# The second superblock's keys by masks and DMAs, and another order of the opening, in a conditioned transformer block

## The chip, the cores and the metric

The kernel runs on one NeuronCore of a Trainium2 chip. The metric is the device time of one execution in microseconds. The profile shows five engines: PE (TensorE, matmuls), DVE (VectorE), ACT (ScalarE), POOL (GpSimd) and SP (SyncE, which only issues DMAs here); ACT issues some DMAs as well.

## What is computed

A block of a diffusion transformer on x of 128 batches of 32 tokens with 128 features: 16 heads of 8 features, a hidden width of 512, all in float32. Six vectors per batch come from the condition.

```python
ada = (c @ W_ada + b_ada)[:, None, :]
shift1, scale1, gate1, shift2, scale2, gate2 = jnp.split(ada, 6, axis=-1)
h = _layernorm(x) * (1.0 + scale1) + shift1
Q = (h @ Wq + bq).reshape(B, N, NHEAD, HEAD_DIM)      # K, V alike
scores = jnp.einsum('bqhd,bkhd->bhqk', Q, K) / np.sqrt(HEAD_DIM)
attn = jax.nn.softmax(scores, axis=-1)
attn_out = jnp.einsum('bhqk,bkhd->bqhd', attn, V).reshape(B, N, D_MODEL)
x = x + gate1 * (attn_out @ Wo + bo)
h = _layernorm(x) * (1.0 + scale2) + shift2
return x + gate2 * (jax.nn.gelu(h @ W1 + b1, approximate=False) @ W2 + b2)
```

## The kernel before

The 4096 tokens are cut into NS = 8 superblocks of T = 512 (16 batches); unit u is superblock u in the attention part and superblock u − 8 in the feed-forward part. A superblock is two pairs, so pair n belongs to superblock n // 2. Each engine has one program in a fixed, handwritten order, and semaphores join them: nothing is scheduled by a tool, an instruction that waits holds up all that stands behind it on its engine.

Per superblock t: DVE takes statistics of x (`stats_in`, `finish_stats`), POOL raises the variance to −1/2 (`rstd_units`) and normalises in two steps (`normalize`: subtract the mean, multiply by rstd). PE transposes the result into ps_x (`xn_transposes`), DVE multiplies it by 1 + scale (`scale_h`), POOL adds the shift (`shift`). From the third superblock on, ACT and POOL split h into a high and a low part (`high_of_h`, `low_of_h`), from which PE makes K, Q and V in three matmuls each (`project_k`, `project_q`, `project_v`); the first two superblocks use single float32 matmuls (`product`).

The score product of a batch (`scores(n)`, L395) takes kexp, in which the 16 heads of K stand in 8 slots of 512 columns with zeros around them. For t >= 2 it is made in this way: ACT masks K twice into kTm (`mask_k`, L651), and SP copies from there in eight DMAs of 64 KB (`expand_k`, L212); mask_k(t) waits until the copies of t − 1 have landed, since kTm is one tile. For the first two superblocks ACT (and DVE, for 4 slots) writes all slots itself, masked, by `place_k` (L642), 8 instructions for each half of 256 columns. V is spread by four DMAs (`expand_v`, L223).

Then DVE takes the maximum and subtracts it (`less_max`), ACT exponentiates (`exps`), PE transposes (`prob_transposes(n, 0)` and `(n, 1)`, L405), ACT copies (`take_probT`, L673), PE multiplies by V (`values(n)`, L419), and DVE normalises (`normalize_heads`). Output projection, gate and residual of superblock t − 1 and t − 2 are interleaved.

The loop `attend(t)`, t = 1 to 7, exists once per engine. On PE it runs: prob_transposes(2t−1, 0), xn_transposes(t+2), prob_transposes(2t−1, 1), project_q(t+1), values(2t−1), scores(2t+1), prob_transposes(2t, 0), attn_transposes(t−1), project_v(t+1), prob_transposes(2t, 1), project_k(t+2), out_project(t−1), values(2t), scores(2t+2). All that stands ahead of it is called the opening here. In the opening DVE takes the statistics of superblocks 0 to 5, in attend(1) those of 6 and 7. The four later conditions (gate1, shift2, scale2, gate2) are multiplied on PE into ps_b after the first probabilities' transposes and taken over by DVE.

## Time and profile before

| what | before |
|---|---|
| median of 3 runs | 178.67 us (176.56 to 178.87) |
| the profiled execution's own time | 177.03 us |
| span from its first to its last instruction | 175.2 us |
| PE, DVE, ACT, POOL busy, share of the span | 89%, 82%, 66%, 55% |
| mean granted TensorE clock, share of full | 0.99 |

The span is that of the profiled execution; 1.8 us of its time lie outside it. Busy shares are averages over stages: the opening (up to about 35 us), the rounds of attention (up to about 114 us) and the feed-forward part have limits of their own. The two levels of TensorE's clock are 1.2 and 2.4 GHz, and a granted clock of 0.50 in a row is the lower one.

### The profile page before, as it was taken

The numbers are of one execution on the slowest core, as the hardware profiler recorded it, in microseconds if no ns is written. First come the engines' busy times: TensorE is split into PE (matmuls) and PEld (weight loads), VectorE is DVE, ScalarE is ACT, GpSimd is POOL, SyncE is SP. The second block draws the span as 40 slices with busy tenths as digits, with TensorE's granted clock in tenths as the row PEclk, the third lists the DMA queues.
The fourth block names the chain that finished last, engine by engine and source line by source line (L and its number), as shares of the span: only waits on it lengthen the run. The fifth ranks groups of instructions, "written<-read, shape, count | busy, mean of one in ns | idle before, by whom it ended". The sixth has DMA issues, their size and how long they took to land.

```text
span 175.2 us, 5344 instructions
## 1 busy us (share of the span) xinstructions
PE 155.7 (89%) x2121; PEld 116.2 (66%) x2121; DVE 143.7 (82%) x325; ACT 115.6 (66%) x188; POOL 96.3 (55%) x99
## 2 busy tenths in 40 slices
PE   1488486889999999999999999999989989999992
PEld 0454255367777786867777877688758867888860
DVE  2798964799999989999999899967697839778763
ACT  2339279487858376665684644986957867988960
POOL 7339953618429856182390652893275988964100
PEclk9999997899999999999999999999999999999999
DMA  4940172036353452444615520000002202102212
GB/s 145 271 110 0 33 199 81 14 77 100 71 80 65 87 90 54 79 66 85 94 33 95 82 66 5 7 0 4 0 0 60 64 0 60 50 10 60 64 42 78
DMA packets 13286, 11.29 MB, mean 64 GB/s; under 512 B 1727, under 2 KB 11214, under 8 KB 13262
## 3 DMA queue, kind: packets, MB, share of 16 engines
q1 hardware_dynamic: 12126, 10.17, 26.8%
q10 hardware_dynamic: 1136, 0.79, 1.5%
q8 instruction: 17, 0.28, 0.7%
q14 instruction: 7, 0.06, 0.1%
HBM read 3.35 MB, written 2.10 MB: 31 GB/s over the span
## 4 chain that ended last, share of the span: by engine, by line
PE 70%; POOL 10%; DVE 6%; ACT 5%; issue 4%; DMA 2%; SPq 1%; POOLq 0%
PE ps_o L419 14%; PE ps_p L405 9%; PE ps_s L395 9%; PE ps_b L437 4%; PE ps_q L356 2%; PE ps_q L358 2%; PE ps_x L350 2%; PE ps_q L357 2%; POOL hT L292 2%; POOL xn L287 2%; ACT kexp L642 2%; PE ps_b L443 2%; PE ps_k L356 2%; POOL rstd L261 2%; PE ps_b L432 2%
## 5 line engine op out<-in xcount | busy, mean ns | idle before, releaser
L292 POOL TENSOR_TENSOR hT<-hT,adaT 128x512 f32<-128x512 f32 x15 | 18.4, 1225 | 41.1 <-DVE hT L788 41.1
L673 ACT ACTIVATE probT<-ps_p 128x512 f32<-128x512 f32 x32 | 19.2, 599 | 27.8 <-PE ps_p L405 27.8
L844 DVE TENSOR_TENSOR hid_lo<-hid,hid_hi 128x512 fp32r<-128x512 f32 x32 | 23.8, 746 | 9.7 <-ACT hid L699 9.6
L419 PEld LDWEIGHTS ps_o<-vexp,probT 128*32 128x32 f32 x1024 | 23.7, 111 | 11.5 <-issue 8.1
L419 PE MATMUL ps_o<-vexp,probT 128*32 128x36 f32 x1024 | 25.5, 200 | 2.7 <-ACT probT L673 2.7
L296 POOL TENSOR_TENSOR h_lo<-hT,h_hi 128x512 fp32r<-128x512 f32 x14 | 18.0, 1284 | 17.4 <-ACT h_hi L687 17.4
L804 DVE TENSOR_REDUCE smax<-ps_s 128x32 f32<-128x1024 f32 x16 | 19.6, 1223 | 2.5 <-PE ps_s L395 2.3
L405 PE MATMUL ps_p<-ident,prob 128*128 128x128 f32 x128 | 20.2, 280 | 0.8 <-ACT probT L673 0.7
L395 PE MATMUL ps_s<-kexp,qT 64*32 64x256 f32 x512 | 18.9, 408 | 1.7 <-DVE qT L933 1.7
L261 POOL TENSOR_TENSOR rstd<-var,minus_half 128x4 f32<-128x4 f32 (+1 forms) x17 | 17.0, 1005 | 5.8 <-DVE var L780 4.8
L405 PEld LDWEIGHTS ps_p<-ident,prob 128*128 128x128 f32 x128 | 14.1, 140 | 9.2 <-issue 7.5
L808 DVE TENSOR_TENSOR sdif<-ps_s,smax 128x1024 f32<-128x1024 f32 x16 | 19.6, 1224 | 0.6
L667 ACT ACTIVATE prob<-sdif 128x1024 f32<-128x1024 f32 x16 | 16.9, 1058 | 2.0 <-DVE sdif L808 2.0
L287 POOL TENSOR_TENSOR xn<-xn,rstd 128x512 f32<-128x512 f32 x15 | 17.1, 1141 | 1.2
L284 POOL TENSOR_TENSOR xn<-x_sb,mv 128x512 f32<-128x512 f32 x15 | 16.9, 1127 | 0.0
L768 DVE BATCH_NORM_STATS2 bn<-x_sb 128x6 f32<-128x128 f32 x64 | 14.3, 276 | 1.4 <-DMA x_sb<-in_x_dram 1.4
L687 ACT ACTIVATE h_hi<-hT 128x512 fp32r<-128x512 f32 x14 | 8.9, 638 | 8.5 <-POOL hT L292 8.4
L395 PEld LDWEIGHTS ps_s<-kexp,qT 64*32 64x32 f32 x512 | 8.2, 112 | 5.9 <-DVE qT L933 2.7
L698 ACT ACTIVATE hid_hi<-ps_s,biasT 128x512 fp32r<-128x512 f32 x16 | 11.0, 686 | 1.0 <-PE ps_s L358 0.8
L642 ACT ACTIVATE kexp<-ps_k,kbias,kmask 128x256 f32<-128x256 f32 x24 | 11.3, 607 | 0.0
L699 ACT ACTIVATE hid<-ps_s,biasT 128x512 f32<-128x512 f32 x16 | 11.0, 690 | 0.0
L788 DVE TENSOR_TENSOR hT<-ps_x,adaT 128x512 f32<-128x512 f32 x15 | 10.2, 680 | 1.0 <-PE ps_x L350 1.0
(157 smaller groups left out, 345.1 us busy)
## 6 DMA issues: line engine op xcount, KB each, us to landing
kexp<-kTm SPq DMA_DIRECT2D x48, 64.0 KB, 2.3
vexp<-vx SPq DMA_DIRECT2D x32, 72.0 KB, 2.0
x_sb<-in_x_dram SPq DMA_DIRECT2D x7, 256.0 KB, 5.2
out_dram<-x_sb SPq DMA_DIRECT2D x7, 256.0 KB, 2.3
w_sb<-in_L_cond_W_dram SPq DMA_DIRECT2D x2, 256.0 KB, 4.2
x_sb<-in_x_dram SPq DMA_DIRECT2D x2, 128.0 KB, 2.9
wada_sb<-in_L_cond_W_ada_dram ACTq DMA_DIRECT2D x1, 256.0 KB, 5.4
wada_sb<-in_L_cond_W_ada_dram ACTq DMA_DIRECT2D x1, 128.0 KB, 3.1
```

Of the source, the lines that this page charges most:

```text
L261: pool.tensor_tensor(rstd[:, c], var[:, c], minus_half[:, 0:c.stop - c.start], ALU.pow).then_inc(rstd_ready, 1)
L284: pool.tensor_tensor(xn3, x3, along_features(mv[:, c, 0]), ALU.subtract).then_inc(xn_sub, 1)
L287: pool.tensor_tensor(xn3, xn3, along_features(rstd[:, c]), ALU.mult).then_inc(xn_ready, 1)
L292: pool.tensor_tensor(h, h, ada(SHIFT2 if u >= NS else SHIFT1, u % NS), ALU.add).then_inc(h_ready, 1)
L296: pool.tensor_tensor(h_lo[u % 2][:, :], hT[u % 2][:, :], h_hi[u % 2][:, :], ALU.subtract).then_inc(hlo_ready, 1)
L395: last = nc.tensor.matmul(ps_s[b * N:(b + 1) * N, o:o + HR * N], qT[p][rows, q], kexp[p][rows, :, q], start=True, stop=True)
L405: last = nc.tensor.transpose(ps_p[:, g * P:(g + 1) * P], prob[n % 2][:, o:o + P], ident[:, :])
L419: last = nc.tensor.matmul(ps_o[b * N:(b + 1) * N, o:o + Q4 * VW], probT[n % 2][:, j, g * P + b * N:g * P + (b + 1) * N], vexp[p][:, :, ((n ...
L673: nc.scalar.activation(probT[n % 2][:, j, :], ps_p[:, :], ACT.Copy).then_inc(probT_ready, 1)
L804: nc.vector.tensor_reduce(smax[n % 2][:, :], heads, axis=AX.X, op=ALU.max).then_inc(max_ready, 1)
L808: nc.vector.tensor_tensor(pair_heads(sdif[n % 2]), heads, smax[n % 2][:, :].unsqueeze(2).to_broadcast([P, 2 * H, N]), ALU.subtract).then_i ...
L844: nc.vector.tensor_tensor(hid_lo[:, c, :], hid[:, c, :], hid_hi[:, c, :], ALU.subtract).then_inc(hid_lo_ready, 1)
```

## The change

- K of the second superblock goes the way of the later ones: `mask_k(1)` on ACT and `expand_k(1)` on SP, in place of 16 `place_k` instructions. The slots that the DMAs leave alone are zeroed first, 2 by DVE, 1 by POOL, 5 by ACT.
- The bias rows' tiles are no longer cleared, their rows are loaded ahead of x(1), and V's row goes to the second set, which PE transposes into ps_o in the opening.
- The second half of the first h is copied by ACT and finished by POOL; ACT also adds the bias to q's second half and to q of superblock 1. DVE writes 3 slots of kexp(0), ACT 5.
- PE multiplies the four later conditions ahead of K of superblock 1, and ACT takes them over in attend(1). `scores(2)` stands ahead of `values(0)`. V of superblock 1 goes to ps_k. `project_k(2)` and the output bias move into attend(1).
- On ACT mask_k(2) now stands after exps(2).
- In attend(1) to attend(3) scale_h goes to ACT (copy) and POOL (multiply), for h of superblocks 3, 4 and 5. The statistics of superblocks 4 to 7 are taken in attend(1) (4 and 5), attend(2) (6) and attend(3) (7).

The core of the diff:

```diff
@@ SP @@
-            load_x(1)
-            sp.wait_ge(rows_zero, 2)
             load_row(0, b_ada, ADA_B, 6)
             load_row(0, bk, K_B, 1)
             load_row(0, bq, Q_B, 1)
-            load_row(0, bv, V_B, 1)
+            load_x(1)
+            load_row(1, bv, 0, 1)
+            load_row(1, bo, 1, 1)
+            load_row(1, b2, 2, 1)
+            load_row(1, b1, 3, FC)
             load_x(2)
             load_x(3)
...
             def expand_k(t):
                 p = t % 2
-                sp.wait_ge(k_ready, t - 1)
-                sp.wait_ge(s_ps, 2 * t - 2)
+                sp.wait_ge(k_ready, t)
+                if t > 1:
+                    sp.wait_ge(s_ps, 2 * t - 2)
+                else:
+                    sp.wait_ge(kexp_zero, 5)
...
             expand_v(0)
+            expand_k(1)
             load_x(6)
@@ POOL @@
+            pool.memset(kexp[1][:, 4, :], 0.0).then_inc(kexp_zero, 1)
...
             def shift(u):
                 h = per_batch(hT[u % 2][:, :])
+                if u in COPIED:
+                    pool.wait_ge(h_raw, u - 2)
+                    pool.tensor_tensor(h, h, ada(SCALE1, u), ALU.mult).then_inc(h_scaled, 1)
                 pool.wait_ge(h_scaled, u)
...
+            pool.wait_ge(wk_in, 16)
+            split_weights(0, wk_lo, wk_sb, wk_hi)
+            pool.wait_ge(wq_in, 16)
+            split_weights(1, wq_lo, wq_sb, wq_hi)
...
+            second_h()
+            rstd_units(1)
+            normalize(1)
+            pool.wait_ge(wv_ready, 1)
+            split_weights(2, wv_lo, wv_sb, wv_hi)
             rstd_units(2)
-            normalize(2)
+            less_mean(2)
             shift(1)
+            times_rstd(2)
             pool.memset(vexp[1][:, :, :, :], 0.0).then_inc(vexp_zero, 1)
+            rstd_units(3)
+            less_mean(3)
...
-                if t < 3:
-                    rstd_units(*((3,), (4, 5), (6, 7))[t])
-                else:
-                    rstd_units(t + 5)
-                normalize(t + 3)
-                if t == NS - 1:
-                    rstd_units(t + 6)
+                if t > 0:
+                    rstd_units(STATS_ORDER[t + 2 if t < 3 else 2 * t - 1 if t < 5 else t + 4])
+                    normalize(t + 3)
+                if t in (3, 4, NS - 1):
+                    rstd_units(STATS_ORDER[2 * t if t < 5 else t + 5])
@@ PE @@
             def scores(n):
...
+                if t and n % 2 == 0:
+                    if t > 1:
+                        pe.wait_ge(q_ready, t - 1)
                     pe.wait_ge(kexp_in[p], kexp_count(t))
...
             def attend(t):
...
                 prob_transposes(n - 1, 1)
+                if t == 1:
+                    project_k(2)
+                    out_bias()
                 if t + 1 < NS:
                     project_q(t + 1)
@@ ACT @@
+            def take_conditions():
+                act.wait_ge(ada_ps, 2)
+                act.wait_ge(scale2_ready, 1)
+                for r in (GATE1, SHIFT2, SCALE2, GATE2):
+                    bias = scale2_bias[:, :] if r == SCALE2 else biasT[:, ADA_B + r:ADA_B + r + 1]
+                    last = nc.scalar.activation(adaT[:, r, :], ps_b[:, (r - GATE1) * B:(r - GATE1 + 1) * B],
+                                                ACT.Identity, bias=bias)
+                last.then_inc(ada_ready, 1)
+
+            def copy_h(u):
+                act.wait_ge(xnT_ps, u)
+                if u == 3:
+                    act.wait_ge(v_ps, 2)
+                else:
+                    act.wait_ge(hlo_ready, u - 3)
+                nc.scalar.activation(hT[u % 2][:, :], ps_x[:, :], ACT.Copy).then_inc(h_raw, 1)
...
+            clear_k(slice(2, 4))
             act.wait_ge(nmr_ready, 1)
...
+            clear_k(slice(5, 6))
+            act.wait_ge(xnT0_ps, 2)
+            nc.scalar.activation(hT[0][:, SECOND], ps_p[:, 0:HALF], ACT.Copy).then_inc(h0b_raw, 1)
             act.wait_ge(kbias_ready, 2)
-            act.wait_ge(k0_ps, 2)
-            place_k(0, range(HR // 2, HR), ps_s[:, 0:HALF], FIRST)
+            act.wait_ge(k0_ps, 1)
+            place_k(0, range(K0_DVE, HR), ps_s[:, 0:HALF], FIRST)
             act.wait_ge(k0_ps, 3)
             place_k(0, range(HR), ps_k[:, 0:HALF], SECOND)
+            act.wait_ge(q0_ps, 2)
+            early_q(qT[0][:, SECOND], ps_b[:, 0:HALF])
+            clear_k(slice(6, 8))
             exps(0)
+            mask_k(1)
             take_probT(0, 0)
-            act.wait_ge(k_ps, 1)
-            place_k(1, range(HR), ps_k[:, FIRST], FIRST)
+            act.wait_ge(q_ps, 1)
+            early_q(qT[1][:, :], ps_q[:, :])
             take_probT(0, 1)
             exps(1)
             high_of_h(2)
-            place_k(1, range(HR), ps_k[:, SECOND], SECOND)
 
             def attend(t):
                 n = 2 * t
                 take_probT(n - 1, 0)
                 if t == 1:
+                    take_conditions()
+                take_probT(n - 1, 1)
+                if t + 2 in COPIED:
+                    copy_h(t + 2)
+                exps(n)
+                if t == 1:
                     mask_k(2)
-                take_probT(n - 1, 1)
-                exps(n)
@@ DVE @@
+            nc.vector.memset(kexp[1][:, 0:2, :], 0.0).then_inc(kexp_zero, 1)
...
             def attend(t):
                 n = 2 * t
                 less_max(n)
                 if t > 1:
                     add_attention(t - 2)
-                scale_h(t + 2)
                 if t == 1:
-                    stats_in(6)
-                    finish_stats(6)
+                    v_blocks(1)
+                    normalize_heads(0)
+                if t + 2 not in COPIED:
+                    scale_h(t + 2)
+                if t < 4:
+                    stats_in((4, 6, 7)[t - 1])
+                    finish_stats((4, 6, 7)[t - 1])
...
                 normalize_heads(n - 1)
+                if t == 1:
+                    out_bias()
...
                 if t == 1:
-                    stats_in(7)
-                    finish_stats(7)
+                    stats_in(5)
+                    finish_stats(5)
```

PE before, from the second half of the first scores on (kexp1 and hT1 belong to superblock 1; 32x256 x16 is a score product, 32x36 x32 one by V):

```order
L395 MATMUL ps_s<-kexp0,qT0 32x256 x16
L478 MATMUL ps_k<-hT1,wk_sb 128x512
L405 MATMUL ps_p<-ident,prob0 128x128 x4
L478 MATMUL ps_q<-hT1,wq_sb 128x512
L350 MATMUL ps_x<-ident,xn0 128x128 x4
L405 MATMUL ps_p<-ident,prob0 128x128 x4
L481 MATMUL ps_b<-condT,wada_sb 128x128 x4
L419 MATMUL ps_o<-vexp0,probT0 32x36 x32
L395 MATMUL ps_s<-kexp1,qT1 32x256 x16
L478 MATMUL ps_q<-hT1,wv_sb 128x512
```

The same stretch of PE's program in the changed code:

```order
L532 MATMUL ps_b<-condT,wada_sb 128x128 x4
L529 MATMUL ps_k<-hT1,wk_sb 128x512
L446 MATMUL ps_s<-kexp0,qT0 32x256 x16
L456 MATMUL ps_p<-ident,prob0 128x128 x4
L529 MATMUL ps_q<-hT1,wq_sb 128x512
L456 MATMUL ps_p<-ident,prob0 128x128 x4
L395 MATMUL ps_x<-ident,xn0 128x128 x4
L446 MATMUL ps_s<-kexp1,qT1 32x256 x16
L470 MATMUL ps_o<-vexp0,probT0 32x36 x32
L529 MATMUL ps_k<-hT1,wv_sb 128x512
```

The conditions moved from behind the transposes to ahead of the K product, and the score product on kexp1 changed places with the product by V.

ACT before, from the end of the opening into attend(1), which begins with the first probT1:

```order
L642 ACTIVATE kexp1<-ps_k,kbias,kmask 128x256 x8
L673 ACTIVATE probT0<-ps_p 128x512
L667 ACTIVATE prob1<-sdif1 128x1024
L687 ACTIVATE h_hi0<-hT0 128x512
L642 ACTIVATE kexp1<-ps_k,kbias,kmask 128x256 x8
L673 ACTIVATE probT1<-ps_p 128x512
L651 ACTIVATE kTm<-ps_k,kbias2,kmask2 128x512 x2
L673 ACTIVATE probT1<-ps_p 128x512
L667 ACTIVATE prob0<-sdif0 128x1024
```

ACT in the changed code, from the same h_hi0 on:

```order
L766 ACTIVATE h_hi0<-hT0 128x512
L752 ACTIVATE probT1<-ps_p 128x512
L722 ACTIVATE adaT<-ps_b,biasT 128x128 x2
L722 ACTIVATE adaT<-ps_b,scale2_bias 128x128
L722 ACTIVATE adaT<-ps_b,biasT 128x128
L752 ACTIVATE probT1<-ps_p 128x512
L732 ACTIVATE hT1<-ps_x 128x512
L746 ACTIVATE prob0<-sdif0 128x1024
L710 ACTIVATE kTm<-ps_k,kbias2,kmask2 128x512 x2
```

The writes of kexp1 are gone, and the masking of the third superblock's K (kTm) stands behind the conditions, the second copy, the copy of h and the exponential.

## Rows read from the trace of the kernel before

**Rows 1.** Windows: busy us (instructions) of PE, PEld, DVE, ACT, POOL; clock; DMA
```profile
25.40:27.70 2.30, 0.03 (x1) 0.02 (x1) 2.01 (x12) 2.30 (x6) 0.78 (x1) 1.00 0.84 231
28.70:29.60 0.90, 0.90 (x35) 0.82 (x35) 0.00 (x0) 0.90 (x3) 0.49 (x1) 0.50 0.07 18
56.00:67.60 11.60, 11.60 (x233) 8.75 (x233) 10.80 (x21) 7.27 (x12) 8.97 (x9) 1.00 0.42 75
```

**Rows 2.** The chain that ended last: start us, us, what
```profile
3.30 3.12 DMA bias_rows<-in_L_cond_bv_dram
...
44.35 1.50 PE ps_o L419 x64
45.86 1.02 PE ps_s L395 x32
```

**Rows 3.** Timeline, PE, opening: start us, us, line op out<-in xcount [idle before <-releaser]
```profile
9.51 2.05 PE L478 MATMUL ps_s<-hT,wk_sb 128*128 128x256 f32 x4 [0.86 <-DVE hT L918]
...
13.82 1.64 PE L395 MATMUL ps_s<-kexp,qT 64*32 64x256 f32 x32 [0.56 <-DVE qT L933]
...
21.24 1.13 PE L478 MATMUL ps_k<-hT,wk_sb 128*128 128x512 f32 x2 [1.63 <-POOL hT L292]
...
24.38 1.06 PE L481 MATMUL ps_b<-condT,wada_sb 128*128 128x128 f32 x8
27.71 1.89 PE L419 MATMUL ps_o<-vexp,probT 128*32 128x36 f32 x64 [2.28 <-ACT probT L673]
29.53 1.96 PE L395 MATMUL ps_s<-kexp,qT 64*32 64x256 f32 x32
...
32.69 0.27 PE L535 MATMUL ps_b<-ident,bias_rows 128*128 128x128 f32 x1
...
34.80 0.60 PE L405 MATMUL ps_p<-ident,prob 128*128 128x128 f32 x4
```

**Rows 4.** Timeline, PE, attend(1) and attend(2)
```profile
45.79 1.09 PE L395 MATMUL ps_s<-kexp,qT 64*32 64x256 f32 x32
...
48.25 0.63 PE L405 MATMUL ps_p<-ident,prob 128*128 128x128 f32 x4
...
52.58 0.60 PE L432 MATMUL ps_b<-ident,attn 128*128 128x128 f32 x4
```

**Rows 5.** Timeline, DVE, attend(1) and attend(2)
```profile
38.72 0.86 DVE L768 BATCH_NORM_STATS2 bn<-x_sb 128x6 f32<-128x128 f32 x4
...
40.12 0.35 DVE L818 RECIPROCAL rsum<-ps_o 128x32 f32<-128x32 f32 x1
...
51.70 0.42 DVE L822 TENSOR_TENSOR attn<-ps_o,rsum 128x256 f32<-128x256 f32 x1
```

**Rows 6.** Timeline, ACT, opening to attend(2)
```profile
13.47 3.76 ACT L642 ACTIVATE kexp<-ps_k,kbias,kmask 128x256 f32<-128x256 f32 x8
18.10 1.06 ACT L667 ACTIVATE prob<-sdif 128x1024 f32<-128x1024 f32 x1 [0.87 <-DVE sdif L808]
...
35.92 1.44 ACT L651 ACTIVATE kTm<-ps_k,kbias,kmask 128x512 f32<-128x512 f32 x2
...
44.32 1.45 ACT L651 ACTIVATE kTm<-ps_k,kbias,kmask 128x512 f32<-128x512 f32 x2
...
47.51 0.60 ACT L673 ACTIVATE probT<-ps_p 128x512 f32<-128x512 f32 x1 [0.70 <-PE ps_p L405]
```

**Rows 7.** Timeline, POOL, normalize of the second superblock
```profile
13.74 1.04 POOL L287 TENSOR_TENSOR xn<-xn,rstd 128x512 f32<-128x512 f32 x1
```

**Rows 8.** Timeline, SP's issues of the expansions
```profile
19.71 2.50 SPq L223 DMA_DIRECT2D vexp<-vx  x4
...
37.39 5.12 SPq L212 DMA_DIRECT2D kexp<-kTm  x8
...
47.35 5.97 SPq L212 DMA_DIRECT2D kexp<-kTm  x8
```

**Rows 9.** The instructions of tile kexp: from issue to landing
```profile
DMA to landing us min/median/max: 2.3/2.3/3.5
```

262 lines of the change are left out of this document (143 added, 119 removed).

## The prediction

> **What bounds the kernel now.** I read the busy time by stage first. In a full round of the attention loop (56.0 to 67.6 us) PE is busy for all 11.60 us; DVE follows at 10.80. In the opening it is otherwise: from 25.4 to 27.7 us PE does next to nothing [rows 1]. So the end of the kernel moves one for one with the moment at which the rounds come to run at PE's pace, and a change to the opening is worth what it moves that moment, unless it slows a round. The chain of work that ended last gives the first link of the opening, a bias row's DMA that takes 3.12 us to land [rows 2].
>
> The timeline of PE gives the marks of the opening: K of the first superblock at 9.51, scores(0) at 13.82, K of the second superblock at 21.24, values(0) at 27.71, scores(2) at 29.53, and at 34.80 the transposes that open attend(1) [rows 3]. A mark further on is scores(4) at 45.79, the first score product on keys that came by DMA [rows 4].
>
> **What the changed code does to these marks.** I lay out each engine's instructions in their new order, each at the later of its predecessor's end and its last wait. On PE, DVE and ACT a following instruction starts some 0.1 us before the end shown for one; a hop between engines costs about 0.04.
>
> *Head.* SP no longer waits for cleared rows and issues the rows of ADA, K and Q ahead of x(1), without V's. The last goes out at 2.5 instead of 3.30 [rows 2] and lands 0.8 earlier. Conditions and the first half of h follow, so K's products start at 8.7 instead of 9.51. The copy for ACT goes first (9.76), the one for DVE is there at 10.7, K of the second half at 12.46. DVE writes 3 slots instead of 4, at the 0.47 us that ACT needs for one (3.76 for 8 [rows 6]), then q: 12.6. scores(0) starts at 12.65, not 13.82.
>
> *K of the second superblock.* ACT writes the 8 slots of the second half in 3.76 us [rows 6], 12.5 to 16.2, and then q's second half, to 16.7. PE's four conditions now stand ahead of the K product and use the bank of that q, so they start at 16.75 and take 1.06 [rows 3]; the K product starts at 17.75. Its h is ready at 17.5: var(1) at 10.4, then on POOL a power, a subtraction and a product, some 1.04 each [rows 7], the split of V's weights, the power and the subtraction of unit 2, and the shift. So 17.75 instead of 21.24, and K is done at 18.9. At this point the gain is 3.5 us.
>
> *From there to scores(2).* Before, ACT wrote kexp(1) itself, twice 8 slots. Now it masks K into kTm (1.44 us [rows 6]), to 20.35. SP has just ended the four issues of V (2.50 us [rows 8], from 17.95 to 20.45) and issues the eight of K. The nearest row is that of the next superblock: 5.12 us for eight [rows 8], so the last begins 4.55 after the first, and lands 2.3 later [rows 9]. That is 27.35. The zeroing of the rest (ACT 5 slots of 512 columns, DVE 2, POOL 1) lies in idle time: DVE and POOL wait for the first x then, ACT for nmr and, for the last two slots, in most of the 0.87 us that it idled ahead of the first exp [rows 6]. Without that cover two slots cost about one exp, 1.06 us. scores(2) stands in PE's queue right behind the transposes of superblock 2, which end at 21.9. PE idles from 21.9 to 27.35, with values(0) queued behind the wait.
>
> *The clock.* Before, PE idled from 25.4 to 27.7, and in the row of 28.70 to 29.60 its granted clock is 0.50, the 1.2 GHz level [rows 1]. values(0), scores(2) and the V product took 4.98 us together, 27.71 to 32.69 [rows 3]. The idle stretch is now more than twice as long, so I take the clock as low from the first of the three and add 0.3, since values(0) had its first microsecond at the full clock: 5.3. attend(1) opens at T = 32.65, for 34.80. At the full clock the three would take 1.50 and 1.02 (as from 44.35 on [rows 2]) and about 0.9, 3.4 in all, T = 30.75. The Trainium skill's page "TensorE: Matmul & The Clock Gate", section "HAM oscillation — how this bites in real kernels", says in general that a long enough wait for data lets the array fall back to the slow clock, so that the next burst starts cold. By that rule T is 32.65; were it not to hold here, 30.75. The trace agrees: after 2.3 us of idleness the clock was 0.50.
>
> *attend(1) on ACT.* In this step I see the gain go. Before, mask_k(2) came right behind the first probT copy: kTm at 35.92, done at 37.36, which is 2.56 after attend(1) opened [rows 6]. Now it stands behind that copy, four conditions, a second copy, copy_h(3) and exps(2). From T: transposes 0.64; copy 0.5; conditions 1.6 (0.4 each, a little under the 0.47 of a slot twice as wide); copy 0.5; copy_h 0.5; exp 0.97; kTm 1.44 [rows 6]. Sum 6.15, so k_ready(2) comes at 38.8, later than before although T is 2.15 earlier. Then 4.55 of issue and 2.3 of landing: T + 13.0 = 45.65. PE itself needed 10.99 from 34.80 to 45.79; with project_k(2) now inside and project_q held until the conditions are out I get T + 11.55, 44.2. It waits 1.4 us, and scores(4) starts at 45.65 against 45.79: a gain of 0.15.
>
> *One more link.* mask_k(3) may not overwrite kTm before that landing. It started at 44.32 and now starts at 45.7, 1.4 later. Before probT at 47.51 ACT had 0.70 of idle time [rows 6]; that is used up, and the copy comes 0.7 later, so ends at 48.8. PE's transposes behind it began at 48.25 [rows 4] and now begin at 48.8. A gain of 0.15 becomes a loss of 0.5.
>
> *Rounds 2 and 3.* DVE loses a scale_h (0.60) and takes a unit of statistics (1.40, from 38.72 to 40.12 [rows 5]) ahead of normalize_heads, which ends 0.8 later. PE's attn_transposes had a margin of 0.46 there (attn done at 52.12, transposes at 52.58) [rows 4, 5]. With PE 0.5 late in any case nothing is added; were it on time, some 0.3 a round, 0.6. The h chain of these rounds starts 0.9 earlier on ACT than it did on DVE and has a POOL product of 1.04 [rows 7] more; it just holds. From round 4 on the code is the old one, and nothing is given back.
>
> **Sum.** Second K −3.5; DMA instead of ACT up to scores(2) +1.3; the three pieces after it, about 0; ACT's string, issue and landing +2.0 (so −0.15 at scores(4)); kTm's reuse +0.65: **+0.5 us on a span of 175.2**. The profiled execution took 177.03, so 177.5 on its scale; the median of the runs is 178.67, 1.64 above it, so 179.2 on that. I take the middle, **178.3**.
>
> **Rivals.**
> - *The clock doesn't fall, or is back early.* For: nothing in the rows but that pieces can begin at the full clock, as values(0) did. Against: an idle stretch twice as long. T and all that follows move by up to −1.9; the end then gains 1.4, 175.6 on the profile's scale. Chance 0.22, with all cases that gain between 1 and 3.5 us (a quicker head among them).
> - *The wait for kexp(2) isn't there either.* scores(4) then starts at T + 11.55 with T = 30.75, at 42.3: 3.5 gained, 173.5, and over 2% with a head that is a little faster than I think. Against: both rows of issue in the early rounds are 5.12 and 5.97 us. Chance 0.11.
> - *Slower: the expansions.* Eight issues took 5.97 us at 47.35 [rows 8], and a landing up to 3.5 [rows 9]. kexp(1) and kexp(2) are both waited for now, so each is paid: up to 0.75 + 1.2, twice, beyond the 0.5; with one slow of the two 1.7 to 2.5 in all, 178.7 to 179.5 on the profile's scale, with both up to 4.4, 181.4. It decides from 5.5 us per eight issues on. For: x and weight loads now queue right behind kexp(1). Against: SP's queue is quiet ahead of it. Chance 0.12 below 2% and 0.07 above.
> - *DVE becomes the bound of rounds 2 and 3*: 0.6 beyond the forecast, 178.1 on the profile's scale. It needs a PE that is on time. Chance 0.04.
>
> My forecast, within about 1 us of 0.5, has 0.44.
>
> **Numbers.** About 2% (3.6 us) is what a measurement of this kernel can tell from no change; the three runs span 176.56 to 178.87. Faster by over 2%: 0.11. Within: 0.82. Slower: 0.07. The range goes from 175.4 (1.6 gained on the profile's scale) to 180.4 (1.7 lost on the median's).
>
> **What would show each step.** scores(0) near 12.65; the K product on hT1 near 17.75; k_ready(1) near 20.4 and scores(2) near 27.35, with PE idle for over 5 us ahead of it; a granted clock of 0.5 after it; attend(1) from 32.6; mask_k(2) ending near 38.8, and PE waiting for a DMA at scores(4), at 45.6. I am wrong if the eight issues of kexp(1) take well under 4.5 us, if scores(4) doesn't wait, or if a later round takes other than 11.6.

## The result and the profile after

The changed kernel is a little slower: median 178.97 us (178.10 to 180.66, 20 runs) beside 177.99 (176.56 to 179.82, 20 runs) for the kernel before, a ratio of 1.0128, 95% interval 1.0096 to 1.0159. By the ratio the loss is 2.3 us, by the two medians 1.0; either is within the 2% of the forecast, and the time is inside its range. But the prediction's 178.3 lay below the median of before that it was made from (178.67), and the time went the other way. The ratio leaves out the slower state that this program has in some executions. The two measures of the loss differ by 0.7 points all the same, so differences of that size between two versions of the changed kernel are not taken as shown below. The profiled execution grew from a span of 175.2 us to 177.1, where the sum of the prediction had +0.5.

The page of the kernel after, busy time by engine (busy us, share of the span, instructions):

```profile
span 177.1 us, 5354 instructions
PE 156.2 (88%) x2121; PEld 116.4 (66%) x2121; DVE 139.2 (79%) x314; ACT 116.3 (66%) x188; POOL 101.2 (57%) x104
```

No share moved by more than three points, so the shares tell nothing of the 1.9 us. The timeline of PE does (columns as in [rows 3]):

```profile
12.06 1.10 PE L446 MATMUL ps_s<-kexp,qT 64*32 64x256 f32 x32 [0.17 <-DVE qT L1031]
...
17.06 1.13 PE L529 MATMUL ps_k<-hT,wk_sb 128*128 128x512 f32 x2
...
27.84 1.96 PE L446 MATMUL ps_s<-kexp,qT 64*32 64x256 f32 x32 [6.21 <-DMA kexp<-kTm]
...
33.08 0.60 PE L456 MATMUL ps_p<-ident,prob 128*128 128x128 f32 x4
...
46.00 1.10 PE L446 MATMUL ps_s<-kexp,qT 64*32 64x256 f32 x32 [1.50 <-issue]
...
49.12 0.63 PE L456 MATMUL ps_p<-ident,prob 128*128 128x128 f32 x4 [0.56 <-ACT probT L752]
...
57.02 1.57 PE L470 MATMUL ps_o<-vexp,probT 128*32 128x36 f32 x64
...
66.18 0.66 PE L483 MATMUL ps_b<-ident,attn 128*128 128x128 f32 x4 [0.69 <-DVE attn L925]
...
69.45 0.74 PE L470 MATMUL ps_o<-vexp,probT 128*32 128x36 f32 x25
```

In the order of these rows: scores(0), the K product of superblock 1, scores(2) behind 6.21 us of idleness, the transposes that open attend(1), scores(4) behind a second wait of 1.50, the transposes behind it behind 0.56, values(4), the attn transposes of attend(3) behind 0.69, values(6). The marks side by side:

| us | before | forecast | after |
|---|---|---|---|
| scores(0) | 13.82 | 12.65 | 12.06 |
| K product, superblock 1 | 21.24 | 17.75 | 17.06 |
| scores(2) | 29.53 | 27.35 | 27.84 |
| attend(1) opens | 34.80 | 32.65 | 33.08 |
| scores(4) | 45.79 | 45.65 | 46.00 |
| transposes behind scores(4) | 48.25 | 48.8 | 49.12 |
| values(4) | 56.04 | before + 0.5 | 57.02 |
| values(6) | 67.56 | before + 0.5 | 69.45 |

The 4.18 us won by the K product are down to 1.69 at scores(2) and are gone at scores(4). The transposes are 0.87 late, values(4) 0.98, values(6) 1.89: what the span lost is complete there, about half of it by the end of round 2 (the 0.98 at values(4)), the other half in round 3 alone.

These are single executions. Two of the kernels below have the same program up to scores(4) but for work of DVE off this path, and had scores(4) at 45.19 and 45.03, not 46.00. So a difference of up to 1.0 us at this mark is not laid to an edit by itself.

The granted clock in windows (columns as in [rows 1]):

```profile
25.40:27.70 2.30, 0.00 (x0) 0.00 (x0) 0.00 (x0) 0.00 (x0) 0.34 (x1) 0.50 0.64 112
...
31.50:32.50 1.00, 1.00 (x21) 0.86 (x18) 0.89 (x1) 0.00 (x0) 0.00 (x0) 0.76 0.13 38
32.50:34.00 1.50, 1.50 (x10) 0.94 (x8) 0.72 (x2) 0.29 (x1) 0.00 (x0) 1.00 0.00 0
```

PE stopped at 21.6. The clock is at its lower level, 0.50, in every window from 25.4 to 31.5, and at 1.00 from 32.5 on, for attend(1).

SP's issues in the same execution (start, us, what):

```profile
17.00 3.94 SPq L234 DMA_DIRECT2D vexp<-vx  x4
21.05 4.96 SPq L223 DMA_DIRECT2D kexp<-kTm  x8
...
38.63 4.93 SPq L223 DMA_DIRECT2D kexp<-kTm  x8
```

ACT, the masks of the third and the fourth superblock:

```profile
37.11 1.50 ACT L710 ACTIVATE kTm<-ps_k,kbias,kmask 128x512 f32<-128x512 f32 x2
...
46.00 1.45 ACT L710 ACTIVATE kTm<-ps_k,kbias,kmask 128x512 f32<-128x512 f32 x2 [3.03 <-DMA kexp<-kTm]
```

kTm begins 4.03 us after attend(1) opens; before, it began 1.12 after [rows 6], so it is 1.19 later in spite of an attend(1) that opens 1.72 earlier. mask_k(3) then stands 3.03 us before a tile whose copies haven't landed, and the copy of probT behind it is what the second wait of 0.56 is for.

### The profile page after: what moved, and what is told of

Read it like the earlier page. It is cut to its first block, busy times and chain, and to the rows that moved or that the text cites. A ratio compares the mean times of both kernels' runs of the same rounds, so it can differ in the third digit from the quotient of the medians.

```text
span 177.1 us, 5354 instructions
## 1 busy us (share of the span) xinstructions
PE 156.2 (88%) x2121; PEld 116.4 (66%) x2121; DVE 139.2 (79%) x314; ACT 116.3 (66%) x188; POOL 101.2 (57%) x104
## 4 chain that ended last, share of the span: by engine, by line
PE 60%; DVE 11%; SPq 7%; POOL 6%; issue 5%; ACT 5%; DMA 5%; POOLq 0%; ACTq 0%
PE ps_o L470 12%; PE ps_p L456 7%; PE ps_s L446 7%; SPq L223 5%; PE ps_b L488 3%; DMA kexp<-kTm 3%; SPq L234 2%; DVE bn L864 2%; PE ps_q L401 2%; PE ps_q L403 2%; PE ps_q L402 2%; PE ps_x L395 2%; PE ps_p L512 2%; POOL hT L315 2%; PE ps_k L401 2%
## 5 line engine op out<-in xcount | busy, mean ns | idle before, releaser
L315 POOL TENSOR_TENSOR hT<-hT,adaT 128x512 f32<-128x512 f32 x15 | 18.4, 1227 | 26.0 <-DVE hT L884 25.8
L470 PEld LDWEIGHTS ps_o<-vexp,probT 128*32 128x32 f32 x1024 | 24.2, 113 | 9.4 <-issue 6.8
L470 PE MATMUL ps_o<-vexp,probT 128*32 128x36 f32 x1024 | 26.1, 203 | 0.0
L446 PE MATMUL ps_s<-kexp,qT 64*32 64x256 f32 x512 | 18.4, 397 | 7.9 <-DMA kexp<-kTm 6.2
L313 POOL TENSOR_TENSOR hT<-hT,adaT 128x512 f32<-128x512 f32 x3 | 3.2, 1051 | 19.5 <-ACT hT L732 19.5
L710 ACT ACTIVATE kTm<-ps_k,kbias,kmask 128x512 f32<-128x512 f32 x14 | 10.1, 780 | 3.6 <-DMA kexp<-kTm 3.0
```

Source lines behind the costliest of these rows:

```text
L315: pool.tensor_tensor(h, h, ada(SHIFT2 if u >= NS else SHIFT1, u % NS), ALU.add).then_inc(h_ready, 1)
L446: last = nc.tensor.matmul(ps_s[b * N:(b + 1) * N, o:o + HR * N], qT[p][rows, q], kexp[p][rows, :, q], start=True, stop=True)
L470: last = nc.tensor.matmul(ps_o[b * N:(b + 1) * N, o:o + Q4 * VW], probT[n % 2][:, j, g * P + b * N:g * P + (b + 1) * N], vexp[p][:, :, ((n ...
```

## Round 3

DVE in round 3 of the kernel after:

```profile
62.73 0.86 DVE L864 BATCH_NORM_STATS2 bn<-x_sb 128x6 f32<-128x128 f32 x4
63.63 0.38 DVE L873 BATCH_NORM_AGGREGATE mv<-bn 128x2 f32<-128x6 f32 x4
64.04 0.98 DVE L876 TENSOR_SCALAR var<-mv 128x4 f32<-128x4 f32 x1
...
65.70 0.42 DVE L925 TENSOR_TENSOR attn<-ps_o,rsum 128x256 f32<-128x256 f32 x1
```

POOL in the same stretch:

```profile
63.94 1.05 POOL L315 TENSOR_TENSOR hT<-hT,adaT 128x512 f32<-128x512 f32 x1
```

The unit of statistics takes DVE from 62.73 to 64.93, 2.20 us and not the 1.40 of [rows 5], since the variance, four numbers in each partition, takes 0.98 us. It ends within 0.03 of POOL's shift at 64.99. Where POOL has nothing under way it takes 0.17 (35.92 us); the other long ones of this kernel (1.81 at 18.18, 0.57 at 43.63, 0.51 at 51.51) end within 0.03 of an instruction of POOL too. The scale_h that went away there was 0.60. So attn ends at 66.12 and PE waits 0.69 for it. In the kernel before PE did not wait at this place:

```profile
62.34 0.48 DVE L768 BATCH_NORM_STATS2 bn<-x_sb 128x6 f32<-128x128 f32 x2
62.93 0.36 DVE L818 RECIPROCAL rsum<-ps_o 128x32 f32<-128x32 f32 x1
63.32 0.42 DVE L822 TENSOR_TENSOR attn<-ps_o,rsum 128x256 f32<-128x256 f32 x1
...
64.34 0.60 PE L432 MATMUL ps_b<-ident,attn 128*128 128x128 f32 x4
```

There attn is done at 63.74, 0.60 ahead of PE. The reciprocal starts 0.59 behind the two statistics, for 0.40 in the kernel after (64.93 to 65.33), as it waits for values(5); so DVE had about 0.2 more to give. The round from values(4) to values(6) is 12.43 us long, for 11.52 before.

In round 2 another wait is a little longer than before. K of superblock 4 needs the low part of h, which POOL makes last in the chain of copy, product and shift:

```profile
53.87 1.29 POOL L319 TENSOR_TENSOR h_lo<-hT,h_hi 128x512 fp32r<-128x512 f32 x1 [0.74 <-ACT h_hi L766]
...
55.30 0.47 PE L401 MATMUL ps_k<-h_hi,wk_lo 128*128 128x512 f32 x1
```

It ends at 55.16, and PE follows 0.14 later, 0.70 behind the start of the transposes ahead of it (54.60). Where nothing holds this product it follows 0.35 or 0.36 behind them, as in round 3 of both kernels; in round 2 of the kernel before it was 0.60.

## The experiments

All ratios are against the kernel before. An edit is made to the changed kernel unless it is said that it is made to the kernel before.

**Mask before the exponential.** mask_k(2) is put ahead of exps(2) on ACT, one place forward in its queue:

```diff
+                if t == 1:
+                    mask_k(2)
                 exps(n)
-                if t == 1:
-                    mask_k(2)
```

> The changed kernel with one line moved: on ACT, in attend(1), mask_k(2) stands ahead of exps(2) instead of behind it. Theory A (the wait for kexp(2) at scores(4) is set by ACT's string and passes on through kTm): mask_k(2) ends one exponential earlier, about 1.0 us (37.6 instead of 38.6), scores(4) starts near 45.0 instead of 46.00, the probT transposes of pair 3 near 48.3 instead of 49.12, and the whole gains 0.6 to 1.0. Theory B (the rounds are bound elsewhere by then, by DVE): scores(4) moves, but the end gains under 0.3.

178.64 us, ratio 1.0083 (1.0042 to 1.0123), span 176.9. kTm began 0.93 earlier, at 36.18, and SP's eight issues began at 37.71 instead of 38.63. But the last copy took 3.7 us to land instead of 2.9, and PE started scores(4) at 45.88, 0.12 earlier than after:

```profile
45.88 1.10 PE L446 MATMUL ps_s<-kexp,qT 64*32 64x256 f32 x32 [1.37 <-issue]
```

The step forward in the queue is there; in this profile a slower landing took nearly all of it. The intervals of this run and of the changed kernel overlap, so the gain of 0.6 to 1.0 us of the first theory is not shown.

**The same line alone, in the kernel before.** mask_k(2) is put behind exps(2), with everything else as it was:

```diff
-                if t == 1:
-                    mask_k(2)
                 take_probT(n - 1, 1)
                 exps(n)
+                if t == 1:
+                    mask_k(2)
```

> The kernel before with one line moved as in the change: on ACT, in attend(1), mask_k(2) stands behind exps(2). Theory A (this order alone takes the margin of kexp(2) and more): mask_k(2) ends near 40.6 instead of 37.36, the last kexp(2) lands near 47.5, scores(4) starts there instead of at 45.79, mask_k(3) behind it, and the end loses 1.7 to 2.5 us (1.0% to 1.4%). Theory B (the landings are not what scores(4) waits for): within 0.3 us.

180.47 us, ratio 1.0149 (1.0103 to 1.0195), span 178.6. ACT, both masks:

```profile
39.86 1.43 ACT L651 ACTIVATE kTm<-ps_k,kbias,kmask 128x512 f32<-128x512 f32 x2
...
48.79 1.45 ACT L651 ACTIVATE kTm<-ps_k,kbias,kmask 128x512 f32<-128x512 f32 x2 [3.45 <-DMA kexp<-kTm]
```

PE around the second of them:

```profile
48.79 1.10 PE L395 MATMUL ps_s<-kexp,qT 64*32 64x256 f32 x32 [1.59 <-issue]
...
51.90 0.63 PE L405 MATMUL ps_p<-ident,prob 128*128 128x128 f32 x4 [0.55 <-ACT probT L673]
```

kTm comes at 39.86 instead of 35.92 [rows 6]. 0.65 of that was there before the moved line was reached, since attend(1) opened at 35.45 in this execution, for 34.80. From there kTm took 4.41 us, for 1.12, and scores(4) 13.34, for 10.99. scores(4) now waits, and so does mask_k(3), 3.45 us. This line alone, without the new opening, costs about as much as the whole change (ratios 1.0149 and 1.0128, the first from four executions). So the earlier opening of the changed kernel was spent by this place or by others. How much of it the line takes in the changed kernel itself is not shown, since moving it there brought scores(4) forward by only 0.12.

**Conditions taken over in the opening.** take_conditions goes from attend(1) to the idle time of ACT ahead of it:

```diff
             high_of_h(2)
+            take_conditions()
...
                 take_probT(n - 1, 0)
-                if t == 1:
-                    take_conditions()
                 take_probT(n - 1, 1)
```

> The changed kernel with ACT taking the four conditions over in the opening, behind the cast of h of superblock 2, where it idles 9.53 us in the changed kernel's trace, instead of between the two probT copies of attend(1). Theory A (ACT's string in attend(1) sets k_ready(2)): the string is 1.2 us shorter, mask_k(2) ends near 37.4 instead of 38.6, project_q(2) and values(1) come 0.3 earlier, and the end gains between 0.4 (if the last landing of kexp(2) stays near 45.9, as when mask_k(2) alone came 0.9 earlier) and 1.2. Theory B (the string doesn't matter): nothing.

178.28 us, ratio 1.0045 (1.0016 to 1.0074), span 176.5. ACT in attend(1):

```profile
33.14 0.60 ACT L752 ACTIVATE probT<-ps_p 128x512 f32<-128x512 f32 x1 [8.01 <-PE ps_p L456]
34.55 0.60 ACT L752 ACTIVATE probT<-ps_p 128x512 f32<-128x512 f32 x1 [0.81 <-PE ps_p L456]
...
36.47 1.45 ACT L710 ACTIVATE kTm<-ps_k,kbias,kmask 128x512 f32<-128x512 f32 x2
```

attend(1) opened at 32.51, 0.57 earlier than after, as scores(2) did in this execution (27.28). From there kTm took 3.96 us, hardly less than the 4.03 of after: where the conditions stood, ACT now waits 0.81 for the transposes of the second copy. They had been covered but for some 0.1, so my 1.6 for them was hardly a part of the path. scores(4) came at 45.40, with 1.52 of idleness ahead; nearly all of the 0.60 that it is earlier is that of scores(2). The ratio is below that of the changed kernel by 0.8 points, which the chain seen here does not explain.

**Statistics away from round 3.** stats(6) at the end of attend(1), stats(7) in attend(2), none in attend(3):

```diff
-        STATS_ORDER = (1, 2, 3, 4, 5, 6, NS, 7) + tuple(range(NS + 1, UNITS))
+        STATS_ORDER = tuple(range(1, UNITS))
...
-                if t < 4:
-                    stats_in((4, 6, 7)[t - 1])
-                    finish_stats((4, 6, 7)[t - 1])
+                if t < 3:
+                    stats_in((4, 7)[t - 1])
+                    finish_stats((4, 7)[t - 1])
...
                 normalize_heads(n)
+                if t == 1:
+                    stats_in(6)
+                    finish_stats(6)
```

> The changed kernel with the statistics of superblock 6 taken at the end of attend(1), where DVE idles 1.61 us ahead of less_max(4), those of 7 in attend(2), and none in attend(3). Theory A (the second part of the loss, 0.9 us between the values product at 57.02 and the one at 69.45, is DVE's statistics ahead of normalize_heads in attend(3)): PE's 0.69 us of idle time ahead of the attention transposes in that round is gone, that stretch takes 11.5 instead of 12.4, and the end gains 0.9. Theory B (it is the copy of h on ACT and its product on POOL that slow the round): the stretch stays at 12.4 and nothing is gained.

178.78 us, ratio 1.0054 (1.0005 to 1.0102), span 175.7. PE in round 3 of this kernel:

```profile
56.21 1.57 PE L470 MATMUL ps_o<-vexp,probT 128*32 128x36 f32 x64
...
64.01 0.66 PE L456 MATMUL ps_p<-ident,prob 128*128 128x128 f32 x4
64.51 0.60 PE L483 MATMUL ps_b<-ident,attn 128*128 128x128 f32 x4
...
65.64 0.60 PE L456 MATMUL ps_p<-ident,prob 128*128 128x128 f32 x4
66.35 0.47 PE L401 MATMUL ps_k<-h_hi,wk_lo 128*128 128x512 f32 x1
...
68.07 1.09 PE L470 MATMUL ps_o<-vexp,probT 128*32 128x36 f32 x43
```

The wait of 0.69 is gone, and the round takes 11.86 us instead of 12.43. It does not come down to the 11.52 of before, and the rest is the second theory's: the K product stands 0.71 behind the transposes, 0.14 behind the end of POOL's h_lo (66.21), where 0.35 would do. So the copy of h on ACT with its product on POOL costs 0.35 in this round; in the changed kernel DVE's longer wait hid it. The ratio moved by 0.7 points against the changed kernel, with intervals that overlap a little, and the medians are 0.2 us apart, so what the end gained is not settled; values(4) was already 0.81 earlier than after when round 3 began.

**The other way round, in the kernel before.** There the statistics of 6 and 7 are put in attend(2) and attend(3), and POOL's instructions in the order that goes with them:

```diff
                 scale_h(t + 2)
-                if t == 1:
-                    stats_in(6)
-                    finish_stats(6)
+                if t in (2, 3):
+                    stats_in(t + 4)
+                    finish_stats(t + 4)
...
-                if t == 1:
-                    stats_in(7)
-                    finish_stats(7)
```

> The kernel before with the statistics of superblock 6 taken in attend(2) and those of 7 in attend(3), as in the change, and nothing else (scale_h stays on DVE). DVE gets 1.4 us ahead of normalize_heads in two rounds that are PE-bound, with 0.46 of margin in each. Theory A (statistics in a full round cost what is over the margin): PE idles some 0.9 us ahead of the attention transposes in each of the two rounds, and the end loses 1.5 to 2. Theory B (DVE catches up elsewhere in the round): under 0.5.

178.52 us, ratio 1.0071 (1.0035 to 1.0107), span 176.7. The span is 1.5 us longer than before, at the lower end of the first theory. PE waits in both rounds:

```profile
53.28 0.66 PE L437 MATMUL ps_b<-ident,attn 128*128 128x128 f32 x4 [0.48 <-DVE attn L827]
...
65.74 0.66 PE L437 MATMUL ps_b<-ident,attn 128*128 128x128 f32 x4 [0.69 <-DVE attn L827]
```

Values(2) to (4) to (6) take 12.25 and 12.45 us, for 11.76 and 11.52 before. In its round 3 the variance takes only 0.17, but scale_h is still DVE's (0.68), and the wait is again 0.69. So it is the length of DVE's queue ahead of normalize_heads that counts, and not which piece fills it.

**Variance from two tiles.** To see what the variance waits for, it is written as a sum of two tiles in place of a tile and a constant (POOL fills the second tile once, at the start):

```diff
-                nc.vector.tensor_scalar(var[:, c], mv[:, c, 1], EPS, None, ALU.add).then_inc(var_ready, 1)
+                nc.vector.tensor_tensor(var[:, c], mv[:, c, 1], eps4[:, :], ALU.add).then_inc(var_ready, 1)
```

> The changed kernel with DVE's small instruction that adds epsilon to the variance written as a sum of two tiles instead of tile plus constant (same result). In the trace of the changed kernel it takes 0.17 us or 0.5 to 1.8, and the long ones end with an instruction of POOL (64.04 plus 0.98, where POOL's shift runs 63.94 to 64.99). Theory A (that form of the instruction waits for the instruction that POOL has under way, and this is half of the third round's loss): all of them take about 0.17, PE's idle time ahead of the attention transposes near 66 shrinks from 0.69 to nearly 0, and the end gains about 0.6. Theory B (the long ones are something else, such as a wait for its input): durations and end stay.

178.75 us, ratio 1.0063 (1.0025 to 1.0100), span 177.0. DVE:

```profile
18.45 0.16 DVE L878 TENSOR_TENSOR var<-mv,eps 128x4 f32<-128x4 f32 x1
...
63.06 0.97 DVE L878 TENSOR_TENSOR var<-mv,eps 128x4 f32<-128x4 f32 x1
```

The one at 18.45 runs beside POOL's memset of vexp(1) and fell from 1.81 us to 0.16. The one in round 3 runs beside POOL's shift and kept its 0.97, and PE's 0.69 stayed too. The form of the instruction matters beside a memset and not beside a POOL instruction that reads tiles. The Trainium skill ("SBUF — State Buffer", section "SBUF: two separate sides") states this: DVE and GpSimd share a pair of ports as a lock that is held for a whole instruction; DVE wants it in a mode that uses both ports, and with two inputs from SBUF too, but then only against a GpSimd operation that reads SBUF. All four cases in this kernel and the changed one agree with it: the form with a constant waits beside both (1.81 and 0.98 us), that with two tiles beside the shift alone (0.97, and 0.16 beside the memset).

**Memset later.** POOL clears vexp(1) behind low_of_h(2):

```diff
-            pool.memset(vexp[1][:, :, :, :], 0.0).then_inc(vexp_zero, 1)
...
                 low_of_h(t + 2)
+                if t == 0:
+                    pool.memset(vexp[1][:, :, :, :], 0.0).then_inc(vexp_zero, 1)
```

> The changed kernel with POOL's zeroing of vexp(1) (2.02 us at 17.94) moved behind low_of_h(2), into POOL's idle time. In the changed kernel's trace SP's third issue of vexp(0) takes 2.04 us, from 18.27 to 20.31, over just that stretch, and DVE's variance instruction 1.81. Theory A (POOL's long instruction holds both): the four issues take 2.5 instead of 3.94, kexp(1) goes out near 19.8 instead of 21.05, scores(2) starts near 26.6 instead of 27.84, the end gains 1.0 to 1.3. Theory B (the long issue has another cause): DVE's instruction takes 0.17, SP's issue stays long, and the end stays within 0.3.

179.86 us, ratio 1.0122 (1.0027 to 1.0218), span 178.0. The variance at 18.55 is 0.17 long, in its old form, so it was the memset that held it. SP's four issues of V took 3.34 us (3.94 after, 2.50 before [rows 8]). With the memset in its place they took between 2.86 and 4.01 in the other runs that start from the changed kernel, so this one execution says only that they are not back at 2.50 without it. scores(2) came at 27.59, and the end did not come earlier.

**K of superblock 1 by ACT, in the new order.** kexp(1) is written by place_k again, 16 instructions, with no zeroing:

```diff
-            mask_k(1)
+            act.wait_ge(k_ps, 1)
+            place_k(1, range(HR), ps_k[:, FIRST], FIRST)
...
             high_of_h(2)
+            place_k(1, range(HR), ps_k[:, SECOND], SECOND, k_ready)
```

> The changed kernel with kexp(1) written by ACT in 16 instructions again, in the old places (8 ahead of the first probT copy, 8 behind the cast of h), no DMAs and no zeroing for it; all else of the change stays. Theory A (the DMA way as such costs little here, PE waits as long either way): scores(2) starts near 28.9 instead of 27.84, V behind it, attend(1) opens 0.5 to 1.5 later than 33.08, and the end loses up to 1 us. Theory B (the DMA way is what costs): scores(2) starts earlier than 27.8 and the end gains 0.5 or more.

181.65 us, ratio 1.0205 (1.0138 to 1.0272), span 179.4. The second group of eight ends at 29.7 and scores(2) starts at 29.83, 1.99 later than with the DMAs; both theories had it earlier than that. The span is 2.3 longer, though the intervals of the ratios still overlap a little (four executions). So the part of the change that its name speaks of is worth about 2 us in this order; it is not where the time went.

**Values before scores(2).** values(0) and the V product are ready and stand behind a wait that they don't need:

```diff
             xn_transposes(2)
-            scores(2)
             values(0)
             pe.wait_ge(k_ready, 1)
             product(ps_k[:, :], wv_sb, hT[1][:, :], v_ps)
+            scores(2)
```

> The changed kernel with values(0) and the V product of superblock 1 ahead of scores(2) on PE, so that they run while the DMAs of kexp(1) are under way. Theory A (the idle stretch of PE ahead of scores(2) and the work queued behind it set everything after): attend(1) opens near 29.5 instead of 33.08, mask_k(2) ends near 35.5 instead of 38.6, scores(4) starts near 42.8 instead of 46.0, and the end gains 2.5 to 3.2. Theory B (DVE sets it, since V's transposition stands behind less_max(2)): attend(1) opens early, but scores(4) comes only 1.0 to 1.8 earlier and the end gains that much.

176.10 us, ratio 0.9931 (0.9892 to 0.9970), span 175.3. PE:

```profile
22.73 1.57 PE L470 MATMUL ps_o<-vexp,probT 128*32 128x36 f32 x64 [0.86 <-DMA vexp<-vx]
...
28.13 1.75 PE L446 MATMUL ps_s<-kexp,qT 64*32 64x256 f32 x32 [2.77 <-issue]
```

The opening now has one wait of 2.77 in place of 6.21, kTm comes at 34.36, and scores(4) at 44.22, 1.78 earlier than after, which is what the span gained. That is the second theory's number, and the first one's 42.8 was missed: the transposes that open attend(1) at 29.81 ran at the lower clock, and the K product waited 0.75, until 33.14, since DVE's transposition of V, done at 33.04, stood behind less_max(2). By ratio and median this move of three lines beats both kernels; the profiled execution, with 177.14 us, is the longest of its ten.

**PE kept busy.** 44 transposes of the identity, whose results are overwritten, stand in the wait ahead of scores(2):

```diff
             xn_transposes(2)
+            pe.wait_ge(h_scaled, 2)
+            for j in range(44):
+                c = slice(j % SB * P, (j % SB + 1) * P)
+                nc.tensor.transpose(ps_x[:, c], ident[:, :], ident[:, :])
             scores(2)
```

> The changed kernel with 44 needless transposes of the identity into ps_x on PE while it waits for kexp(1) (from 22.4 to about 27.2), so that it isn't idle ahead of scores(2). Their results are overwritten. Theory A (the low clock after the idle stretch costs what the rows say, 5.2 us for three pieces that take 3.5 at the full clock): granted clock 1.00 at scores(2), attend(1) opens near 31.4 instead of 33.08 and the end gains 1.2 to 1.7. Theory B (the clock is hidden by ACT's string and the DMAs behind it): attend(1) opens early but scores(4) doesn't move, gain under 0.3.

176.92 us, ratio 0.9986 (0.9949 to 1.0023), span 175.5. The clock in the window of the three pieces:

```profile
27.70:31.30 3.60, 3.46 (x98) 2.48 (x99) 2.23 (x2) 0.00 (x0) 0.00 (x0) 1.00 0.92 278
```

PE from the added transposes to attend(1):

```profile
22.44 5.02 PE L590 MATMUL ps_x<-ident 128*128 128x128 f32 x44 [0.81 <-DVE hT L888]
27.84 1.10 PE L446 MATMUL ps_s<-kexp,qT 64*32 64x256 f32 x32 [0.38 <-issue]
...
31.34 0.60 PE L456 MATMUL ps_p<-ident,prob 128*128 128x128 f32 x4
```

scores(2) starts at the same 27.84 as after, but the clock is at 1.00 and attend(1) opens at 31.34 instead of 33.08: the lower clock costs 1.74 us over the three pieces (3.50 for 5.24), and scores(4) comes 1.98 earlier.

**Together.** Mask ahead of the exponential, values before scores(2), and in DVE's idle time of the opening v_blocks(1), normalize_heads(0) and the statistics of units 4 and 5, with 6 and 7 in attend(1):

```diff
             less_max(1)
             scale_h(2)
+            v_blocks(1)
+            normalize_heads(0)
+            for u in (4, 5):
+                stats_in(u)
+                finish_stats(u)
```

> The changed kernel with the repairs together: values(0) and V of superblock 1 ahead of scores(2) on PE; mask_k(2) ahead of exps(2) on ACT; DVE takes V's transposition, the heads of pair 0 and the statistics of 4 and 5 while PE waits, those of 6 and 7 in attend(1), none later. If the four places that I name carry the loss, attend(1) opens near 30, scores(4) starts near 42 instead of 46.0 with PE idle for under 1 us ahead of it, rounds 2 and 3 take 11.6 each, and the end gains 4 to 5 us on the changed kernel, which makes it 1.5% to 2% faster than the kernel before. If the DMAs of kexp(2) land near 44 all the same, the gain is only about 3.

173.72 us, ratio 0.9766 (0.9698 to 0.9834), span 172.7. attend(1) opens at 29.17 and scores(4) starts at 42.23, still behind 1.13 of idleness. The rounds from values(2) to (4) to (6) take 11.85 and 11.88 us: PE has no wait for attn, but the K products still stand 0.70 and 0.71 behind the transposes, as h is still copied by ACT.

**Together, second form.** To this are added the conditions in the opening, scale_h on DVE in all rounds, and ACT's casts of the weights ahead of mask_k(3):

```diff
-        COPIED = (3, 4, 5)
+        COPIED = ()
...
                 exps(n + 1)
-                if t + 2 < NS:
-                    mask_k(t + 2)
                 if t == 1:
                     act.wait_ge(w_late_in, 32)
                     high_of_weights(((w1_hi, w1_sb), (w2_hi, w2_sb)))
+                if t + 2 < NS:
+                    mask_k(t + 2)
```

> The kernel with the repairs together (values(0) and V ahead of scores(2), mask_k(2) ahead of exps(2), statistics out of the later rounds), and three more: the conditions taken over in the opening, the two weight casts on ACT ahead of mask_k(3), where it waits for kexp(2) to land, and scale_h of superblocks 3, 4 and 5 on DVE again. Theory A (the reuse of kTm passes the late landing on through ACT): the 0.55 us of PE's idle time near 45 is gone and scores(4) comes near 41.5, so 1 us or more is gained on the 172.7 us span of the version without these three. Theory B: the landing of kexp(2) alone sets it and the gain is under 0.4.

172.30 us, ratio 0.9677 (0.9622 to 0.9732), the fastest kernel of the study. The profiled execution, with 173.97 us, is the longest of its four. PE around scores(4):

```profile
41.46 1.57 PE L470 MATMUL ps_o<-vexp,probT 128*32 128x36 f32 x64
42.96 1.09 PE L446 MATMUL ps_s<-kexp,qT 64*32 64x256 f32 x32
...
45.42 0.63 PE L456 MATMUL ps_p<-ident,prob 128*128 128x128 f32 x4
```

ACT there:

```profile
41.44 1.14 ACT L770 ACTIVATE w_hi<-w_sb 128x512 fp32r<-128x512 f32 x2
42.63 1.45 ACT L710 ACTIVATE kTm<-ps_k,kbias,kmask 128x512 f32<-128x512 f32 x2
```

scores(4) follows values(2) with no wait, and the transposes follow 2.46 us behind it, as in [rows 4]: the casts fill the time in which kTm isn't free, so the probT copy isn't late. With scale_h on DVE again the rounds from values(2) to (4) to (6) take 11.52 and 11.53 us, the 11.52 of round 3 before, and the K products are back at 0.35. The two versions change several things at once; they show that the waits named here can be had together, not what each is worth.

## Why the prediction was wrong

**Head, K product, scores(2).** The head was quicker by 0.6 than forecast and stayed so to the K product (17.06 for 17.75). K was masked at 19.67 instead of 20.35. But SP was issuing V until 20.94, since four issues took 3.94 and not the 2.50 of [rows 8], and so all of that lead was lost. The eight issues took 4.96 for 5.12, the landing 2.3 as forecast, and scores(2) was 0.49 late, which is just how much later than forecast SP was free (20.94 for 20.45).

**Clock.** Right: 0.50 after the long wait. The three pieces took 5.24 us for the 5.3 forecast, and the run with PE kept busy shows that at the full clock they take 3.50 (27.84 to 31.34), near the 3.4 of the sum. By the rule of the Trainium skill that the prediction weighed ("TensorE: Matmul & The Clock Gate", section "HAM oscillation — how this bites in real kernels"), a burst after a long wait starts cold; the two runs agree (0.50 behind 6.21 us without work, 1.00 with the wait filled). The rival that the clock doesn't fall is refuted.

**ACT's string in attend(1).** Right as to the place, off in two sizes that nearly cancel. From the opening of attend(1) to k_ready(2) at 38.61 it took 5.53 and not 6.15, since the conditions lay almost wholly under a wait. From there to scores(4) it took 7.39 and not 6.85, since the last landing took 2.9 us instead of 2.3. So scores(4) came at T + 12.92 for T + 13.0, and PE waited 1.50 for 1.4. The rival without a wait for kexp(2) is refuted, and the rival of the expansions was there in small. The line moved alone in the kernel before shows the same chain; moved back in the changed kernel it gained 0.12 of the 0.93 that it could.

**kTm's reuse.** Right as to the mechanism (mask_k(3) held until 46.00, the transposes behind it by 0.56). scores(4) was 0.35 later than forecast (attend(1) was 0.43 late, and the way from there 0.08 shorter), and the transposes were 0.87 late instead of 0.5: the terms up to here were mis-sized by 0.37 in all.

**Rounds 2 and 3. The step that failed:** "With PE 0.5 late in any case nothing is added". Round 2 added 0.11 (0.98 at values(4), 0.87 at the transposes), and round 3 cost 0.91. PE's lateness gives DVE room only where PE waits for something else between a score product and the place where it needs attn, as for probT in round 2. In round 3 it does not: DVE's chain starts as late as PE's (less_max 1.20 us behind the score product in both kernels), and only the margin inside the round counts. That margin was 0.60 and the 0.2 that DVE idled ahead of the reciprocal, some 0.8 by my estimate from these rows, and not the 0.46 that I read from round 2. So the 0.8 that I had counted would just have fitted, but for a reason that I did not give. What did not fit is a cost that the sum put at nothing: the variance held beside POOL's shift, 0.81 more. With it the transposes of attn came 0.85 later behind their scores (2.37 us for 1.52). The prediction had the place as a rival of 0.6 for two rounds and gave it 0.04, on a condition, a PE that is on time, that isn't one. The run without statistics in round 3, and the kernel before with them, show that DVE's queue makes this wait; what the held variance costs by itself was not isolated, as the form with two tiles did not free it.

The other reason, that the h chain "just holds", failed too. In round 2 the K product started 0.14 behind POOL's h_lo, 0.10 later behind the transposes than before, which is the 0.11 of that round. In round 3 the chain is short by 0.35, which shows once DVE's wait is gone (11.86 us, and 11.88 in the first version together), and goes away when scale_h is DVE's again (11.53 in the second). There the copy starts 0.6 earlier in the round than DVE's scale_h did, and not the 0.9 of the forecast.

**The number.** The profile's sum was +0.5, a small loss. From the two scales (177.5 on the profile's, 179.2 on the median's) I took the middle, 178.3, and so wrote down a time below the median it is measured by. A difference of spans belongs on the median: 178.67 and 0.5 give 179.2, beside 178.97 measured. In a fresh count of the before kernel (177.99) the loss is 1.0 us by the medians, and 2.3 by the ratio. That 179.2 is so near to 178.97 is partly luck: the spans differ by 1.9, not 0.5, and the median of before came out 0.7 lower in the fresh count.

## What to carry to other kernels

When an earlier result makes an engine wait for a DMA, look at what is ready behind the wait: the move that put values(0) and the V product ahead of scores(2) turned a loss of 1.3% into a gain of 0.7% (2.9 us between the medians). The instruction that feeds a chain of DMAs should not stand behind others that can wait: in the kernel before, moving it back cost 1.5%, paid at the landing and at the reuse of its tile. In the changed kernel, with other work still ahead of it, moving it forward by one place brought nothing clear. And a late engine is no cover for work added to another one: if the added work stands in the same loop, both start late, and the margin to compare is the one inside that round. A wait that is gone can also uncover the next one, as that for attn did with that for h.

## What the runs showed of the hardware

- DVE's smallest instruction can last as long as POOL's instruction beside it, which I had not put into the sum: 0.17 us alone, 0.98 and 0.97 beside a POOL sum of two tiles in the two forms, 1.81 beside POOL's memset in the form with a constant and 0.16 in the form with two tiles. It was so in the kernel before as well (0.98 at 56.19), where nothing waited for it. The 1.81 held nothing up either: DVE's next instruction, which reads PSUM, began at 19.32, 0.67 us before the recorded end of the variance, while the one behind the 0.98, which reads SBUF, began at 64.93, 0.09 before it.
- SP's issues aren't even: four of V took 2.50 before [rows 8] and 2.49 in its two variants, but 2.86 to 4.01 in the changed kernels, whose SP program is the same up to there, and one of the four issues of the kernel after took 2.04 us. And the slowest landing of kexp(2) took 2.9 to 3.7 us there and 3.0 in both variants of the kernel before, for 2.5 before. Moving the memset did not end it. What does it was not found.
- The moment at which the clock falls varied. After, it was at 0.50 well ahead of scores(2) (window 25.40 to 27.70). With values first, PE's wait was 2.77, the clock was 1.00 in the window 27.40 to 28.40 and 0.52 in 28.40 to 29.40, so it fell while scores(2) ran, and the transposes and normalised x behind it ran slow instead.
